# Value and projection products in 64-row halves, and engine orders from a list scheduler, in a fused attention and feed-forward layer on 8 cores

### Which function is being tuned?

```python
# x: [4, 4096, 1024]; 16 heads of 64; every fourth key is masked out, and all later ones
def attn(x, Wq, bq, Wk, bk, Wv, bv, Wp, bp):
    q, k, v = heads(x @ Wq + bq), heads(x @ Wk + bk), heads(x @ Wv + bv)
    att = einsum('bhtd,bhsd->bhts', q, k) / sqrt(64)
    att = softmax(where(mask == 0, -inf, att))
    return einsum('bhts,bhsd->bhtd', att, v).transpose(...).reshape(B, T, C) @ Wp + bp

def ffn(x, W, b, logits, u):
    idx = argmax(log_softmax(logits) - log(-log(u)))
    return x @ W[idx] + b[idx]

x = x + layernorm(attn(layernorm(x), ...))
x = x + layernorm(ffn(layernorm(x), ...))
```

### Which lines change?

Inside the attention stage all large products use the 64-row halves of the array. The value product of a step becomes two parts: part 0 multiplies keys 0 to 63 for one head on the upper half while keys 64 to 127 of the other head run on the lower half; part 1 does the other two quarters, after a wait on the semaphore `s_pvhalf` that part 0 raises, and the scores of step s+3 stand between the parts. Projection units go in pairs in the same way, with a wait (`s_pairhalf`) between their first eight and last eight pairs of half-products, in four pieces that other work can stand between. Work goes by step, not by pair of steps. The lead's and the tail's products and those of the small norm units (N, C) keep their form.

The orders of all five engines come from a list scheduler: every job has a modelled duration, a landing delay and the jobs it waits for; the job that can begin first is put next, TensorE choosing between an attention stream and a projection stream by how far each has come. Half of the K and Q evictions of blocks 1 and 2 move from ScalarE to VectorE. The square roots of the layer norms (Ln and Exp on ScalarE before) become an add and a `pow` on GpSimd, except in the lead and the tail. Two VectorE jobs are split in two (`x1`/`xstat`, `final`/`finish`, and `ynorm` by head).

```diff
@@ -79,16 +79,22 @@
 
 
 def unit_us(u):
-    return {"K": 1.32, "Q": 1.73, "V": 1.73, "N": 0.4, "C": 0.2, "O": 1.73, "F": 1.73}[u[0]]
+    if u[0] == "P":
+        return 2 * unit_us(u[1])
+    return {"K": 1.32, "Q": 1.73, "V": 1.73, "N": 0.5, "C": 0.3, "O": 1.73, "F": 1.73}[u[0]]
+
+
+def pairs(units):
+    return [("P", units[i], units[i + 1]) for i in range(0, len(units), 2)]
 
 
 def proj_units(n):
-    q = [("Q", n, e) for e in range(8)]
-    k0, k1 = [[("K", g, e) for e in range(8)] for g in (2 * n, 2 * n + 1)]
-    v0, v1 = [[("V", g, sc, eh) for sc in range(3) for eh in range(2)] for g in (2 * n, 2 * n + 1)]
-    k0 = k0[:3] + [("N", "Q", n, 0)] + k0[3:6] + [("N", "Q", n, 1)] + k0[6:]
-    v0 = v0[:3] + [("N", "K", 2 * n, 0)] + v0[3:5] + [("N", "K", 2 * n, 1)] + v0[5:]
-    v1 = v1[:2] + [("N", "K", 2 * n + 1, 0)] + v1[2:4] + [("N", "K", 2 * n + 1, 1)] + v1[4:] + [("C", n)]
+    q = pairs([("Q", n, e) for e in range(8)])
+    k0, k1 = [pairs([("K", g, e) for e in range(8)]) for g in (2 * n, 2 * n + 1)]
+    v0, v1 = [pairs([("V", g, sc, eh) for sc in range(3) for eh in range(2)]) for g in (2 * n, 2 * n + 1)]
+    k0 = k0[:1] + [("N", "Q", n, 0)] + k0[1:3] + [("N", "Q", n, 1)] + k0[3:]
+    v0 = v0[:1] + [("N", "K", 2 * n, 0)] + v0[1:2] + [("N", "K", 2 * n, 1)] + v0[2:]
+    v1 = v1[:1] + [("N", "K", 2 * n + 1, 0)] + v1[1:2] + [("N", "K", 2 * n + 1, 1)] + v1[2:] + [("C", n)]
     return q + k0 + v0 + k1 + v1
 
 
@@ -106,8 +112,8 @@
 
 
 def post_units():
...
+def pieces(units):
+
+    out = []
     for u in units:
-        n = 8 if u[0] in "KQVOF" else 1
-        for c in range(n):
-            here = out.setdefault(first + int(count * done / total), [])
-            if here and here[-1][0] == u:
-                here[-1] = (u, here[-1][1], c + 1)
-            else:
-                here.append((u, c, c + 1))
-            done += unit_us(u) / n
+        if u[0] == "P":
+            out += [("unit", (u, c, c + 4)) for c in range(0, 16, 4)]
+        else:
...
+def evictor(u):
+    if u[0] == "V":
+        return "dve"
+    if (u[1] // 2 if u[0] == "K" else u[1]) == 3:
+        return "dve"
+    return "act" if u[1] == 0 or u[:2] == ("K", 1) or u[2] % 2 == 0 else "dve"
+
...
+    attention = []
+    for s in range(2 * NP):
+        k = STEPS[s][0]
+        t, new = k // 8, s == 2 * FIRST[k]
+        opens = new and k % 8 == 0
+        job("pe", "qk", s, ("exp", s - 2) if s >= 2 else None,
+            *((("evict", ("K", 2 * t, 7)), ("evict", ("K", 2 * t + 1, 7)), ("evict", ("Q", t, 7))) if opens else ()))
+        job("act", "exp", s, ("qk", s), ("exp", s - 1) if s else None, ("pv", (s - 4, 1)) if s >= 4 else None, ("negc", t) if opens else None)
+        if masked(s):
+            job("pool", "mask", s, ("exp", s))
+        parts = (0, 1) if s + 3 < 2 * NP else (2,)
+        job("pe", "pv", (s, parts[0]), ("mask" if masked(s) else "exp", s), ("ycopy", k - 1) if new and k else None,
+            ("evict", ("V", 2 * t + 1, 2, 1)) if opens else None, ("ones", 0) if opens and t == 3 else None)
+        if parts[1:]:
+            job("pe", "pv", (s, 1), ("pv", (s, 0)))
+        if s < 3:
+            attention.append(("qk", s))
+    for s in range(2 * NP):
+        if s + 3 < 2 * NP:
+            attention += [("pv", (s, 0)), ("qk", s + 3), ("pv", (s, 1))]
+        else:
+            attention.append(("pv", (s, 2)))
...
+def lay_out(jobs, lead, fills, attention):
+
+
...
+    def next_pe():
+        heads = [(i, streams[i][at[i]]) for i in range(2) if at[i] < len(streams[i])]
+        if len(heads) == 2:
+            t = max(t for t in range(NT) if at[0] >= past[t])
+            behind = (at[1] - gone[t]) / size[t] < PACE[t] * (at[0] - past[t]) / steps[t]
+            if behind:
+                heads.reverse()
+        return heads
+
+    while any(todo.values()) or any(at[i] < len(streams[i]) for i in range(2)):
+        best = None
+        for e in ("pe", "act", "dve", "pool", "sp"):
+            options = next_pe() if e == "pe" else [(None, k) for k in todo[e]]
+            for n, (i, k) in enumerate(options):
+                x = ready(k)
+                if x is None:
+                    continue
+                begin = max(x, free[e])
+                rank = (begin, n if e == "pe" else x - URGENT.get(k[0], 0.0))
+                if best is None or rank < best[0]:
+                    best = (rank, e, i, k)
+        if best is None:
+            raise ValueError("nothing can go on: " + str([s[a:a + 2] for s, a in zip(streams, at)]))
+        rank, e, i, k = best
+        put(k, rank[0])
+        if e == "pe":
+            at[i] += 1
+        else:
+            todo[e].remove(k)
+    return queue, landed
+
+
+PACE = [1.05, 1.03, 1.03, 1.0]
...
+        def half_product(u, c, h, first):
+
+            lhs, rhs = operands(u, c)
+            w = 384 if u[0] == "K" else 512
+            return PE.matmul(pj[UNIT_N[u] % 2][:, 0:w], lhs[64 * h:64 * h + 64], rhs[64 * h:64 * h + 64],
+                             start=(first and c == 0), stop=(not first and c == 7), tile_position=(64 * h, 0))
+
+        def pair(part):
+
+            (_, a, b), j0, j1 = part
+            if j0 == 0:
+                bank_free(UNIT_N[a])
+                bank_free(UNIT_N[b])
+                inputs_ready(a)
+            for j in range(j0, j1):
+                c = j % 8
+                if j == 8:
+                    PE.wait_ge(s_pairhalf, PAIR_N[part[0]])
+                if a == ("O", 0, 0) and j < 8 and c % 4 == 0:
+                    PE.wait_ge(s_w["wp", c // 4], 16)
+                if a == ("F", 0, 0) and j < 8:
+                    PE.wait_ge(s_wf[c], 16)
+                if j < 8:
+                    half_product(a, c, 0, True)
+                    mm = half_product(b, c, 1, True)
+                    if j == 7:
+                        mm.then_inc(s_pairhalf, 1)
+                else:
+                    done_a = half_product(a, c, 1, False)
+                    done_b = half_product(b, c, 0, False)
+            if j1 == 16:
+                done_a.then_inc(s_unit, 1)
+                done_b.then_inc(s_unit, 1)
+
...
+        def qk(s):
+            k, parts = STEPS[s]
+            t, hp = k // 8, k % 8
+            if s == 2 * FIRST[8 * t]:
+                qk_ready(t)
+            if s >= 2:
+                PE.wait_ge(s_exp, s - 1)
+            for c, n0, w, off in parts:
+                g, kc = c // 3, 128 * (c % 3)
+                PE.matmul(sps[s % 2][:, 0, off:off + w], Ksb[0:64, g, hp, kc:kc + 128],
+                          QY[0:64, t, hp, n0:n0 + w], start=True, stop=True, tile_position=(0, 0))
+                mm = PE.matmul(sps[s % 2][:, 1, off:off + w], Ksb[64:128, g, hp, kc:kc + 128],
+                               QY[64:128, t, hp, n0:n0 + w], start=True, stop=True, tile_position=(64, 0))
+            mm.then_inc(s_qk, 1)
 
         def qk_ready(t):
-            for u in (("K", 2 * t, 7), ("K", 2 * t + 1, 7), ("Q", t, 7)):
+            for u in (("K", 2 * t, 6), ("K", 2 * t, 7), ("K", 2 * t + 1, 6), ("K", 2 * t + 1, 7), ("Q", t, 6), ("Q", t, 7)):
                 ev_sem, ev_n = evicted(u)
                 PE.wait_ge(ev_sem, ev_n)
 
-        def pv(m):
-            k, _ = STEPS[2 * m]
+        def pv_ready(s):
+            k = STEPS[s][0]
             t, hp = k // 8, k % 8
-            if m == FIRST[k]:
+            if s == 2 * FIRST[k]:
                 if hp == 0:
                     PE.wait_ge(s_evd, EVD_N["V", 2 * t + 1, 2, 1])
                 if t == 3 and hp == 0:
                     PE.wait_ge(s_fixed, 4)
                 if k > 0:
                     PE.wait_ge(s_ycopy, k)
-            for s in (2 * m, 2 * m + 1):
-                if masked(s):
-                    PE.wait_ge(s_mask, MASK_N[s])
-                else:
-                    PE.wait_ge(s_exp, s + 1)
-                _, parts = STEPS[s]
-                for c, n0, w, off in parts:
-                    first = s == 2 * FIRST[k]
-                    final = s == 2 * LAST[k] + 1 and off + w == 428
+            if masked(s):
+                PE.wait_ge(s_mask, MASK_N[s])
+            else:
+                PE.wait_ge(s_exp, s + 1)
+
+        def pv(s, part):
+
+
+            k, parts = STEPS[s]
+            hp = k % 8
+            begins, ends = s == 2 * FIRST[k], s == 2 * LAST[k] + 1
+            if part == 1:
+                PE.wait_ge(s_pvhalf, s + 1)
+            else:
+                pv_ready(s)
+            for i, (c, n0, w, off) in enumerate(parts):
+                stop = ends and i == len(parts) - 1
+                if part == 2:
                     for hd in range(2):
                         h = 2 * hp + hd
                         mm = PE.matmul(yab[0:65, 512 * hd + n0:512 * hd + n0 + w],
                                        Vsb[:, c, 65 * h:65 * h + 65], Pr[:, s % 4, hd, off:off + w],
-                                       start=first, stop=final)
-            mm.then_inc(s_pv, 1)
```

(206 more changed lines are left out.)

257 lines of the change are left out of this document (150 added, 107 removed).

### Where does the old version spend its time?

How to read it: one execution, slowest core, us unless ns; L and a number is a source line. 1 busy time by engine, 2 the same in 40 slices (tenths; PEclk the granted TensorE clock), 3 DMA queues, 4 the chain that set the end, 5 groups by cost and what they waited for, 6 DMA issues and landing times.

```text
span 782.8 us, 13006 instructions; the slowest of 8 cores (768.2 to 782.8 us)
## 1 busy us (share of the span) xinstructions
PE 680.1 (87%) x3725; PEld 297.8 (38%) x3780; DVE 438.3 (56%) x728; ACT 529.6 (68%) x710; POOL 136.0 (17%) x230
## 2 busy tenths in 40 slices
PE   1678898699899999999999969899999999989855
PEld 1344344344344354344434423333333433333322
DVE  4162866775665554643432323367667676876486
ACT  2353156354797686888787848888887888878245
POOL 0110012122121122112111131110110110750100
PEclk9999999999999999999999989999999999999978
DMA  8798547734445060115200080502222323132224
GB/s 207 143 189 173 128 121 171 175 75 103 115 99 127 15 149 15 32 38 83 54 14 15 15 122 8 183 14 68 82 68 82 84 66 109 54 95 83 96 53 134
DMA packets 79060, 71.61 MB, mean 91 GB/s; under 512 B 60432, under 2 KB 62736, under 8 KB 78992
## 3 DMA queue, kind: packets, MB, share of 16 engines
q1 hardware_dynamic: 71936, 59.36, 28.9%
q0 software_dynamic: 6688, 11.14, 9.3%
q10 hardware_dynamic: 368, 0.27, 0.2%
HBM read 60.66 MB, written 8.52 MB: 88 GB/s over the span
## 4 chain that ended last, share of the span: by engine, by line
PE 63%; issue 12%; DVE 8%; ACT 7%; DMA 7%; SPq 1%; another core or an unknown queue 1%; POOL 1%; ACTq 0%; DVEq 0%; POOLq 0%
PE yab L707 18%; PE sps L675 11%; PE pj L632 8%; PE pj L616 7%; PE pj L625 5%; ACT Pr L1138 5%; PE pj L660 4%; PE pj L651 4%; DMA xz<-xq 2%; DMA wkb<-wk 1%; DMA xin<-xkv 1%; DVE lnst L784 1%; DVE lnst L785 1%; DVE Vsb L807 1%
## 5 line engine op out<-in xcount | busy, mean ns | idle before, releaser
L1138 ACT ACTIVATE Pr<-sps,negc 128x1024 bf16<-128x1024 f32 (+1 forms) x416 | 429.6, 1078 | 126.8 <-PE sps L677 117.8
L707 PE MATMUL yab<-Pr,Vsb 128*65 128x512 bf16 (+2 forms) x960 | 210.0, 347 | 6.8 <-DVE yev L886 4.1
L1250 POOL TENSOR_TENSOR Pr<-Pr,mk_sb 128x172 bf16<-128x172 bf16 x192 | 99.9, 540 | 516.3 <-ACT Pr L1138 516.2
L675 PE MATMUL sps<-QY,Ksb 64*128 64x512 bf16 (+2 forms) x480 | 135.0, 347 | 19.8 <-ACT Pr L1138 17.2
L677 PE MATMUL sps<-QY,Ksb 64*128 64x512 bf16 (+2 forms) x480 | 136.4, 350 | 0.0
L707 PEld LDWEIGHTS yab<-Pr,Vsb 128*65 128x65 bf16 x960 | 100.8, 112 | 89.9 <-issue 16.3
L675 PEld LDWEIGHTS sps<-QY,Ksb 64*128 64x128 bf16 x480 | 35.3, 93 | 119.0 <-issue 111.2
L807 DVE TENSOR_TENSOR Vsb<-pj,bvb 128x512 bf16<-128x512 f32 x48 | 33.1, 691 | 64.7 <-PE pj L632 52.0
L625 PE MATMUL pj<-fmQ,wqb 128*128 128x512 bf16 x245 | 58.7, 381 | 4.5 <-ACT QY L1121 2.0
L616 PE MATMUL pj<-fmA,wkb 128*128 128x384 bf16 x256 | 52.5, 350 | 11.0 <-DMA wkb<-wk 4.9
L632 PE MATMUL pj<-wvb,fmA 128*128 128x512 bf16 x182 | 45.9, 382 | 10.6 <-DVE Vsb L807 8.5
(11 more groups left out here) (162 smaller groups left out, 665.6 us busy)
## 6 DMA issues: line engine op xcount, KB each, us to landing
xin<-xkv SPq DMA_DIRECT2D x21, 512.0 KB, 5.0
xr<-xq SPq DMA_DIRECT2D x16, 512.0 KB, 3.6
zb<-zscr SPq DMA_DIRECT2D x31, 256.0 KB, 3.5
xin<-xq SPq DMA_DIRECT2D x12, 512.0 KB, 4.4
out<-xr SPq DMA_DIRECT2D x12, 512.0 KB, 2.6
wkb<-wk POOLq DMA_DIRECT2D x2, 1024.0 KB, 15.7
wqb<-wq POOLq DMA_DIRECT2D x2, 1024.0 KB, 20.5
wvb<-wv POOLq DMA_DIRECT2D x2, 1024.0 KB, 17.5
```

The costliest lines, as they stand in the source:

```text
L675: PE.matmul(sps[s % 2][:, 0, off:off + w], Ksb[0:64, g, hp, kc:kc + 128], QY[0:64, t, hp, n0:n0 + w], start=True, stop=True, tile_position ...
L707: mm = PE.matmul(yab[0:65, 512 * hd + n0:512 * hd + n0 + w], Vsb[:, c, 65 * h:65 * h + 65], Pr[:, s % 4, hd, off:off + w], start=first, st ...
L1138: A.activation(out=Pr[:, s % 4, :, 0:wide], in_=sps[s % 2][:, :, 0:wide], func=AF.Exp, bias=negc[:, k:k + 1], scale=0.125).then_inc(s_exp, 1)
L1250: op = G.tensor_tensor(out=view, in0=view, in1=mk[:, j:j + 1, :].broadcast_to([128, 2, BAND]), op=ALU.mult)
```

### How fast was the old version?

| | before |
|---|---|
| median of 3 runs | 780.4 us |
| fastest run | 780.29 us |
| span of the profiled execution, slowest core | 782.8 us |
| TensorE busy | 680.1 us (87%), 3,725 instructions |
| weight loads busy | 297.8 us (38%), 3,780 instructions |
| VectorE busy | 438.3 us (56%) |
| ScalarE busy | 529.6 us (68%) |
| GpSimd busy | 136.0 us (17%) |
| TensorE's share of the chain that ended last | 63%, "issue" 12% |

### What was expected?

TensorE was taken to bound the kernel from first scores to last value product. Gains of 42, 10 (ordering by step) and 5 less costs of 25, 7 (halved products' pace) and 4 gave 21 us less: 759 us, between 735 and 785.

### What happened to the run time?

Slower: a run takes 6.1% more time than it did.

| | before | after |
|---|---|---|
| median | 780.4 us (780.29 to 787.59, 3 runs) | 830.25 us (828.98 to 832.85, 4 runs) |
| ratio | 1 | 1.0612 (95% interval 1.0565 to 1.066) |
| span of the profiled execution, slowest core | 782.8 us | 831.8 us |
| first scores, last scores (slowest core) | 103.7, 728.1 us | 102.1, 778.2 us |
| end of the lead's last V product | 103.8 us | 124.9 us |

All medians here are of executions in which neither die of four cores was slowed by a lower granted clock, and so are all profiles but that of the kernel with the lead's three jobs mended, of which only cores 4 to 7 are read. By the ratio the kernel after is 48 us slower than before.

The account below looks back on a forecast made before the run.

Parts of the forecast that it names:

- orders and moved evictions I put at 4: Whole kernel: new engine orders and evictions moved from ScalarE to VectorE were estimated to cost 4 us.
- the half wait: Value products: second half waits for the first, 0.1 us in perhaps 250 steps without projection work between, costing 25 us.
- The change of form: Attention stage, TensorE: switching between 64-row scores and 128-row products goes away, 0.2 us per pair of steps, 42 us gained.
- The strongest way in which it could end slower: TensorE too slow for half-products in long runs: 0.03 us more in 2,200 pairs, 66 us, so 825 us; slower had chance 0.14.
- the roots on GpSimd: Layer norms: square roots leave ScalarE, gaining perhaps 5 us.

Follow-up runs that it names:

- the kernel with the lead's three jobs mended: Kernel after, with only the scheduler's model changed: loads of token tiles 10 to 12 wait for wq's second half and land 13 us after issue; 815.31 us, ratio 1.0396.

### Why was the prediction wrong?

The forecast was 759 us, 735 to 785, faster; the kernel took 830.25 us, 6.1% longer than before.

**The main cause** is the new order of the lead stage, with the pairing of the projection units (below) of the same size. The list scheduler's model let the loads of token tiles 10 and 11 start early and land in 4.6 us; in the kernel they are issued only after the second half of `wq` has landed (59.7 us), come in beside the `wv` load and land 9.1 and 12.3 us after their issue. So the scheduler put their statistics ahead of the reduction that frees a projection bank, VectorE stood idle for 17.3 us and TensorE for 18.8, and the lead's last product ended at 124.9 us instead of 103.8. Moving just those two statistics in the kernel before made it take 803.11 us (ratio 1.0228, 1.0144 to 1.0312), 19 us more. Mending just the model of those loads in the kernel after brought it from 830.25 to 815.31 us, and the same mending brought the kernel with both halvings undone (value products and projection units whole) from 809.97 to 799. That is 15 to 19 of the 48 us in the first two cases and 11 to 14 in the third.

**The step that failed outright** is "orders and moved evictions I put at 4" us. It was put down without reading the new order of any engine, and in its place 29 us were measured: with both halvings undone, so with the new orders and the moved work alone, the kernel took 809.97 us (ratio 1.0369, 1.0293 to 1.0445). Part of these 29 us is the lead's wait; another is probably form changes, 689 in that kernel, of which the kernel after has only 45. What could have warned stood in the old trace: the three token loads issued beside the weights at 58 us landed after 9.1, 12.3 and 14.6 us, where the scheduler's model in the change has 4.6 us for every token load after the tenth. An order built from a model is as good as its worst entry.

**The second cause** is the pairing of the projection units: with value products whole, 827.81 us with it against 809.97 without, 16 to 18 us. A pair of units writes both projection banks of this kernel at once, so no bank is left to work in while the other is emptied. In the trace the unbroken pairs behind block 0 stand between waits of 0.8 and 1.0 us, for both banks to be emptied, and lose another 0.33 us between their halves. From the first scores to block 2 TensorE's named waits are 30.6 us with the pairing and 8.7 without, and this stretch is 34 us longer; blocks 2 and 3, where attention work stands between the pairs and form changes fall away, are 14 us shorter. The forecast counted the half wait, the wait of a second half for the first, for the value products alone, and looked at neither of these; its timeline rows all came from block 3 (600 us). The Trainium skill, "TensorEngine Tiling (Array Packing)", section "Restrictions and Gotchas", says that different row tiles can't use the same PSUM bank at once, and warns of PSUM pressure. The pairs' waits agree with the warning; no run here put two row halves into one bank.

**The value halves** brought nothing that can be told from noise: 2 to 3 us more, beside paired projections. Their gain and their cost were both there. The named waits rose by 21 us: with work ordered by step the first half-product of a head pair can stand right behind the last of the pair before, and then waits for VectorE's copy of the only accumulator (28.0 us in all, 3.7 with whole products in pairs of steps, 8.7 with value halves beside whole projections). The forecast's sum had no term for it.

**What was right.** The change of form costs what was said: in the kernel before, 198 steps from scores to projections and 206 from value products to scores hold 46 us of gaps (42 predicted), and in the kernel after 415 form changes have become 45. All gaps without a named wait fell from 62.7 to 24.6 us. But little of it reached the time: blocks 2 and 3 took 411.4 us against 405.0 before. The half wait is there at the size forecast: 0.12 us after the scores, and 17 to 28 us over all 372 places where a value half follows scores, by the way of counting (25 predicted). The Trainium skill, "TensorE: Matmul & The Clock Gate", section "Step-by-step: what each phase is for", says that weight loads are pulled ahead of running products where the row groups don't conflict, or where the load goes to the background weight buffer. The trace agrees in that no gap is left for halves behind halves, nor for whole products behind whole ones; why whole products behind halves lose 0.1 us was not tested.

**The strongest way in which it could end slower** was named with nearly the right time, 825 us, by luck, since its mechanism was wrong: that TensorE can't keep up two half-products per 0.217 us over long runs. It can: eight pairs in a row take 1.72 us, 0.215 each.

**Clock.** TensorE's granted clock was 0.954 instead of 0.978 of full speed on the slowest core. Busy time times the shortfall of the clock gives 15 us more up to the last scores than before. It fell during and behind idle stretches: to 0.50 in the lead's wait, and in the attention stage only during or right behind a wait of TensorE (such as that of 6.2 us at 163 us). So it looks like a consequence of the waits and part of their price; no run tested it by itself.

**What stays open.** Streaming and the shortest waits together grew by 31 us (578.7 to 610.1), of which 12 to 15 come with the pairs and 15 to 21 with the value halves, and no run separated half waits from other losses in it. With both halvings undone and the lead mended the kernel took 799 us and is still 15 us above the one before; its 290 further form changes at 0.1 us would be 29 us, more than all of that. The kernel after has only 45, and no run shows what stands in their place there. What the moved evictions and the roots on GpSimd cost or gave was not measured by itself. ScalarE's busy time fell by 33 us to no visible use, since it waited longer for scores.

### What carries over to other kernels?

Before pricing a change that rebuilds an order, list the new order of each in-order queue where loads come late, and ask of each job that waits for a DMA which bank or buffer is freed behind it. A load's landing time in a model has to be the one of its place: 4.6 us in the model, 9 to 15 beside a weight load in the traces, and only after its real precondition. When products are paired across row halves, count the PSUM banks first: two banks and two halves leave no double buffering.

### What did the runs show that was not expected?

- Two statistics jobs of 1.6 us each, put too early in VectorE's queue of the kernel before, cost 19 us of 784 (803.11 us); nothing in the following 700 us took it back.
- The pairing of projection units cost 34 us in blocks 0 and 1 and gave back 14 in blocks 2 and 3: the same edit costs where projections run alone and gives where attention work stands between them.
- Pairs of 64-row products on both halves of the array keep the pace of whole products over runs of eight (0.215 us a pair of 512 columns), so the form itself costs no throughput in long runs.
- Value halves cost 22 to 24 us beside whole projections (833.65 against 809.97 us) and 2 to 3 beside paired ones.
- A change of form costs 0.1 us, in each direction: 45.8 us over 404 of them in the kernel before.
